# Attention output computed transposed: values stationary, probabilities moving as two fp32r parts

**Profiler page.** The page is one execution under the profiler, slowest core; times in us unless marked ns, Lnnn a source line. Parts: engine busy times, 40 slices in busy tenths (PEclk is TensorE's granted clock), DMA queues, the critical chain, the costliest instruction groups (busy, mean ns, idle before and its releaser), DMA issues.

```text
span 545.9 us, 11349 instructions
## 1 busy us (share of the span) xinstructions
PE 528.7 (97%) x4068; PEld 506.6 (93%) x4068; DVE 277.0 (51%) x926; ACT 166.7 (31%) x329; POOL 70.9 (13%) x59
## 2 busy tenths in 40 slices
PE   6899599999999999999999999999999999999997
PEld 5485397999999999999999999999999999999997
DVE  0443137463736555554647365555556473645542
ACT  0321145514233332415142333324151423332320
POOL 1352207020202020100202020202002020200000
PEclk9989899999999999999999999999999999999999
DMA  8497946154544535243545444352535454433403
GB/s 259 144 271 159 252 98 174 49 129 136 131 141 106 166 75 153 78 131 108 126 134 130 139 113 156 78 154 80 132 102 126 134 131 138 116 106 82 141 1 131
DMA packets 58631, 71.14 MB, mean 130 GB/s; under 512 B 4527, under 2 KB 46515, under 8 KB 58611
## 3 DMA queue, kind: packets, MB, share of 16 engines
q1 hardware_dynamic: 58611, 70.87, 47.1%
HBM read 30.22 MB, written 9.44 MB: 73 GB/s over the span
## 4 chain that ended last, share of the span: by engine, by line
PE 87%; SPq 6%; DMA 3%; ACT 2%; issue 1%; DVE 1%; POOL 0%; ACTq 0%; POOLq 0%
PE o_bank L472 26%; PE q_bank L378 23%; PE v_bank L431 19%; PE s_bank L418 6%; PE q_bank L392 5%; PE o_bank L448 4%; DMA raw_c<-in_wq 2%; SPq L332 1%; SPq L263 1%; DMA q_pack<-nm_lo 1%; PE s_bank L406 1%; PE o_bank L608 1%; PE v_bank L472 1%; SPq L257 1%; ACT wq_hi L799 1%
## 5 line engine op out<-in xcount | busy, mean ns | idle before, releaser
L431 PE MATMUL v_bank<-v_ext,probs 128*128 128x64 f32 x1024 | 129.0, 269 | 0.4 <-ACT probs L726 0.4
L431 PEld LDWEIGHTS v_bank<-v_ext,probs 128*128 128x128 f32 x1024 | 126.8, 192 | 0.6 <-ACT probs L726 0.6
L846 DVE TENSOR_REDUCE neg_max<-q_bank 128x3 f32<-128x360 f32 (+1 forms) x160 | 88.8, 555 | 56.3 <-PE q_bank L392 47.0
L378 PE MATMUL q_bank<-x_hi,wq_hi 128*117 128x256 f32 (+1 forms) x400 | 115.0, 288 | 2.2 <-DVE wq_lo L977 1.8
L726 ACT ACTIVATE probs<-s_bank 128x512 f32<-128x512 f32 x128 | 75.2, 603 | 131.8 <-PE s_bank L418 131.7
L378 PE MATMUL q_bank<-x_hi,wq_lo 128*117 128x256 f32 (+1 forms) x400 | 110.6, 285 | 0.0
L472 PE MATMUL o_bank<-wo_hi,ot_hi 128*128 128x288 f32 x310 | 92.8, 299 | 0.0
L833 DVE TENSOR_TENSOR q_lo<-q_bank,q_hi 117x256 fp32r<-117x256 f32 (+1 forms) x80 | 34.0, 425 | 115.2 <-ACT q_hi L712 115.2
L378 PE MATMUL q_bank<-x_lo,wq_hi 128*117 128x256 f32 (+1 forms) x320 | 91.2, 285 | 0.0
L472 PE MATMUL o_bank<-wo_lo,ot_hi 128*128 128x288 f32 x310 | 89.5, 295 | 0.0
L655 POOL TENSOR_TENSOR x_lo<-x_raw,x_hi 128x1024 fp32r<-128x1024 f32 x16 | 37.9, 2368 | 381.2 <-ACT x_hi L702 381.2
(11 more groups left out here) (105 smaller groups left out, 581.0 us busy)
## 6 DMA issues: line engine op xcount, KB each, us to landing
q_pack<-q_hi SPq DMA_DIRECT2D x96, 180.0 KB
resid<-in_x SPq DMA_DIRECT2D x16, 576.0 KB, 4.5
q_pack<-q_lo SPq DMA_DIRECT2D x48, 180.0 KB
out<-y SPq DMA_DIRECT2D x15, 576.0 KB, 3.3
x_raw<-in_xt SPq DMA_DIRECT2D x16, 512.0 KB, 4.4
x_raw<-in_xt SPq DMA_DIRECT2D x32, 64.0 KB, 3.8
k_pack<-q_pack SPq DMA_DIRECT2D x9, 180.0 KB
raw_a<-in_wk SPq DMA_DIRECT2D x4, 288.0 KB, 3.6
```

The source lines that it names most:

```text
L378: mm = pe.matmul(bank[0:m, 0:TOK], w[0:k, kk, at:at + m], x[0:k, kk, :], start=(n == 0), stop=(n == len(terms) - 1))
L431: mm = pe.matmul(v_bank[t][:, h % PAIRS, :], probs[:, k % RING, a, t * P:(t + 1) * P], v_ext[:, b, h, :], start=True, stop=True)
L846: nc.vector.reduce_max(neg_max[:, t, 0, h:h + heads], bank[:, :, 0:ENC], AX.X, negate=True)
```

**Starting point.**

- median of 3 runs: 546.24 us (543.98 to 546.98)
- profiled execution, own time / span: 547.75 / 545.9 us
- busy PE: 528.7 us, 97%
- busy DVE (VectorE): 277.0 us, 51%
- busy ACT (ScalarE): 166.7 us, 31%
- busy POOL (GpSimd): 70.9 us, 13%
- granted TensorE clock, mean: 0.987 of full speed
- DMA: 71.14 MB, mean 130 GB/s

**Computes.**

```python
lin = lambda x, W: jnp.einsum('bsd,ed->bse', x, W)
q = _heads(lin(hidden_states, Wq), HEADS)
k = _heads(lin(enc, Wk), HEADS);     v = _heads(lin(enc, Wv), HEADS)
kv = _heads(lin(vip, Wk_vip), HEADS); vv = _heads(lin(vip, Wv_vip), HEADS)
out = _sdpa(q, k, v).transpose(0, 2, 1, 3).reshape(b, sq, d)
vip_out = _sdpa(q, kv, vv).transpose(0, 2, 1, 3).reshape(b, sq, d)
return lin(out, Wo) + VIP_SCALE * lin(vip_out, Wo_vip) + residual
```

**Patch.** The values (high part in columns 0 to 35, the vip columns and the ones for the sums behind them, low part in columns 64 to 99) become the stationary side, and the probabilities move, 256 tokens at a time, once as high part and once as low part. ScalarE computes each exponential twice, as fp32 and rounded to fp32r, and GpSimd subtracts. The result has channels on partitions. ScalarE copies its 46 rows to SBUF, VectorE adds the rows of the low part, and transfers within SBUF bring heads, tails, vip rows and sums into the layout of the output projection. The reciprocals of the sums are split in two parts and spread over the partitions by matmuls with a 0/1 matrix (`pick`, a new input), VectorE multiplies, and the split into high and low parts goes to ScalarE and GpSimd. `divide`, `turn_o` and `turned` go. The probabilities have two buffers instead of three, x has one instead of two, the residual is added in place, the low part of Wo is computed in the second unit, and the orders of all engines are rewritten.

```diff
-    RING = 3
+    RING = 2
+    TURNS = 3
+    SUM_AT = HD
+    KEPT = HD + 2 + VIP
...
+            def bring_sums(j, b):
+                u = BATCHES * j + b
+                sp.wait_ge(kept, PAIRS * (u + 1))
+                reach(sp, recip_rdy, u)
+                sp.dma_start(r_sum, o_raw[SUM_AT:SUM_AT + 2, :, :]).then_inc(sums_in, 16)
+            def bring_heads(j, b, c):
+                u = BATCHES * j + b
+                sp.wait_ge(add_rdy, PAIRS * u + 2 * (c + 1))
+                if c % 2 == 0:
+                    reach(sp, otlo_rdy[c // 2], u)
+                sp.dma_start(o_all[:, c, :], o_raw[0:32, PACK * c:PACK * (c + 1), :]).then_inc(repacked, 16)
+            def bring_tails(j, b):
+                reach(sp, tail_rdy, BATCHES * j + b)
+                sp.dma_start(o_all[0:REST, FULL, :], o_raw[32:HD, :, :]).then_inc(repacked, 16)
+            def bring_vip(j, b):
+                reach(sp, otlo_rdy[2], BATCHES * j + b)
+                for half in range(2):
+                    place = half ^ b
+                    sp.dma_start(o_all[place * VROWS:(place + 1) * VROWS, KC, :],
+                                 o_raw[SUM_AT + 2:KEPT, half * PAIRS:(half + 1) * PAIRS, :]).then_inc(repacked, 16)
...
             def values(j, b, k):
                 u = BATCHES * j + b
-                pe.wait_ge(p_rdy, PAIRS * u + k + 1)
-                if k % (PAIRS // 2) == 0:
-                    reach(pe, on_rdy, 2 * BLK * u + BLK * (k // (PAIRS // 2)))
-                for t in range(BLK):
-                    for a in range(2):
-                        h = 2 * k + a
-                        mm = pe.matmul(v_bank[t][:, h % PAIRS, :], probs[:, k % RING, a, t * P:(t + 1) * P],
-                                       v_ext[:, b, h, :], start=True, stop=True)
+                reach(pe, add_rdy, PAIRS * u + k - 1)
+                pe.wait_ge(plo_rdy, PAIRS * u + k + 1)
+                for a in range(2):
+                    h = 2 * k + a
+                    for p in (p_hi, p_lo):
+                        mm = pe.matmul(v_bank[k % 2][0:VC, a, :], v_st[:, b, h, :], p[:, k % RING, a, :],
+                                       start=(p is p_hi), stop=(p is p_lo))
                 mm.then_inc(pv_ps, 1)
-            def turn_o(j, b, t, end=False):
...
+            def spread(j, b, i, end=False):
+                u = BATCHES * j + b
+                if i == 0:
+                    pe.wait_ge(rlo_rdy, u + 1)
+                if isinstance(u, int) and u == 0 and i < 2:
+                    pe.wait_ge(vwlo_rdy, 3 + i)
+                elif not end:
+                    reach(pe, *((mult_rdy, TURNS * u + 1) if i == 2 else (y_rdy, 4 * u - 1 + i)))
+                for half in range(2):
+                    c = 2 * i + half
+                    mm = pe.matmul(sel_bank[end][i][:, half * TOK:(half + 1) * TOK], pick[:, KC + b if c == KC else c, :], r_pair[:],
+                                   start=True, stop=True)
+                mm.then_inc(sel_ps, 1)
...
                 if not before:
                     pe.wait_ge(vvip_raw, 2)
                     turn_vip(v_flat[0], [(e * P, size(e)) for e in range(KC)], vvip_turned)
-                last_turn(0)
                 scores(j, b, 0)
+                queries(nj, nb, 1)
                 scores(j, b, 1)
-                queries(nj, nb, 1)
+                queries(nj, nb, 2)
                 if not before:
-                    pe.wait_ge(v_rdy, 4)
-                    pe.wait_ge(vext_const, 1)
+                    pe.wait_ge(vlo_rdy, 4)
+                    pe.wait_ge(vst_const, 1)
                     pe.wait_ge(vv_rdy, 2)
                 values(j, b, 0)
-                last_turn(1)
+                scores(j, b, 2)
+                queries(nj, nb, 3)
                 values(j, b, 1)
-                for k in (2, 3):
-                    scores(j, b, k)
-                    queries(nj, nb, k)
-                    values(j, b, k)
+                scores(j, b, 3)
+                last_spread(0)
+                last_spread(1)
+                queries(nj, nb, 4)
+                values(j, b, 2)
                 scores(j, b, 4)
-                queries(nj, nb, 4)
-                scores(j, b, 5)
+                last_spread(2)
                 if not before:
                     pe.wait_ge(kdiag1_rdy, PARTS)
                 guide(nj, nb, 0)
-                last_output(0, between=lambda: guide(nj, nb, 1))
+                guide(nj, nb, 1)
+                values(j, b, 3)
+                scores(j, b, 5)
                 guide(nj, nb, 2)
+                last_output(0, between=lambda: guide(nj, nb, 3))
                 values(j, b, 4)
-                guide(nj, nb, 3)
+                guide(nj, nb, 4)
                 scores(j, b, 6)
-                guide(nj, nb, 4)
-                values(j, b, 5)
                 guide(nj, nb, 5)
                 last_output(1, between=lambda: guide(nj, nb, 6))
+                values(j, b, 5)
                 guide(nj, nb, 7)
+                scores(j, b, 7)
                 guide(nj, nb, 8)
-                scores(j, b, 7)
                 values(j, b, 6)
                 guide(nj, nb, 9)
+                last_output(2, between=lambda: turn_max(nj, nb))
                 values(j, b, 7)
-                turn_max(nj, nb)
-                last_output(2)
                 last_output(3)
...
+            def low_probs(j, b, k):
+                u = BATCHES * j + b
+                pool.wait_ge(phi_rdy, PAIRS * u + k + 1)
+                nc.gpsimd.tensor_tensor(p_lo[:, k % RING], p_raw[:, k % RING], p_hi[:, k % RING], ALU.subtract).then_inc(plo_rdy, 1)
+            def low_heads(j, b, i):
+                u = BATCHES * j + b
+                pool.wait_ge(othi_rdy, TURNS * u + i + 1)
+                if i < 2:
+                    c = slice(2 * i, 2 * i + 2)
+                    nc.gpsimd.tensor_tensor(ot_lo[:, c], o_all[:, c], ot_hi[:, c], ALU.subtract).then_inc(otlo_rdy[i], 1)
+                else:
+                    nc.gpsimd.tensor_tensor(ot_lo[:, FULL], o_all[:, KC], ot_hi[:, KC], ALU.subtract).then_inc(otlo_rdy[i], 1)
...
+            def unit(j, b, last):
+                more, before = not (last and b == 1), has_last(j, b)
+                for k in range(PAIRS):
+                    low_probs(j, b, k)
+                    if second(j, b) and k < 3:
+                        split_wo(k)
+                    if k == 3:
+                        if second(j, b):
+                            split_wo(3)
+                            split_wo(4)
+                        if before:
+                            for i in range(TURNS):
+                                low_heads(*last_unit(j, b), i)
+                    if not last and k == 4:
+                        split_x(j + 1, b, 0)
+                    if not last and k == 5:
+                        split_x(j + 1, b, 1)
+                        split_x(j + 1, b, 2)
...
-                nc.scalar.activation(probs[:, k % RING], s_bank[k % 2][:], ACT.Exp, scale=SCALE).then_inc(p_rdy, 1)
-            def turned(j, b, t, half, end=False):
...
+                nc.scalar.activation(p_raw[:, k % RING], s_bank[k % 2][:], ACT.Exp, scale=SCALE)
+                nc.scalar.activation(p_hi[:, k % RING], s_bank[k % 2][:], ACT.Exp, scale=SCALE).then_inc(phi_rdy, 1)
+            def keep(j, b, k):
+                u = BATCHES * j + b
+                act.wait_ge(pv_ps, PAIRS * u + k + 1)
+                if k == 0:
+                    reach(act, repacked, REPACKS * u)
+                    reach(act, sums_in, 16 * u)
+                nc.scalar.copy(o_raw[:, 2 * k:2 * k + 2, :], v_bank[k % 2][0:KEPT]).then_inc(kept, 1)
+            def split_inverse(j, b):
+                u = BATCHES * j + b
+                act.wait_ge(recip_rdy, u + 1)
+                reach(act, sel_ps, TURNS * u)
+                if isinstance(u, int) and u == 0:
+                    act.wait_ge(pair_zero, 1)
+                nc.scalar.copy(r_pair[0:2 * HEADS], r_inv).then_inc(rhi_rdy, 1)
+            def high_heads(j, b, i):
+                u = BATCHES * j + b
+                act.wait_ge(mult_rdy, TURNS * u + i + 1)
+                reach(act, y_ps, 4 * u)
+                nc.scalar.copy(ot_hi[:, 2 * i:2 * i + 2], o_all[:, 2 * i:2 * i + 2]).then_inc(othi_rdy, 1)
...
                 next_queries(0)
-                if more:
-                    last_turned(0)
                 exponentials(j, b, 0)
-                if not more:
-                    last_turned(0)
+                next_queries(1)
                 exponentials(j, b, 1)
-                next_queries(1)
-                last_turned(1)
-                for k in (2, 3, 4):
-                    exponentials(j, b, k)
-                    next_queries(k)
-                    if not before and k > 2:
-                        split_wo(k - 3)
-                exponentials(j, b, 5)
+                next_queries(2)
+                keep(j, b, 0)
+                exponentials(j, b, 2)
```

(230 more changed lines are left out.)

368 lines of the change are left out of this document (161 added, 207 removed).

**Forecast.** TensorE was taken to bound the steady loop: 546 - 56 saved + 24 waits + 6 exposed end + 4 Wo split = 524 us, taken as 518 us since waits may be smaller; 8 in 10 between 500 and 542 us.

**After the run.** Change in run time: +35.6%.

The changed kernel takes 740.08 us (739.86 to 742.37, 4 runs) against 546.58 us of the kernel before: ratio 1.3557, 95% interval 1.3512 to 1.3603. It is slower by about 194 us.

What follows compares the result with a forecast made beforehand.

Steps and rivals of the forecast that it cites:

- the transfers of heads and sums: Added transfers in each unit: they have some 9 us before their use and should hide.
- TensorE bounds the loop: Steady loop, period 29.95 us a unit: matmuls almost end to end, so PE columns taken away shorten the time directly.
- The saving of 3.5 us a unit: TensorE, each unit: 8.0 us of matmuls removed, about 4.5 us added; 56 us saved over 16 units if PE stays full.
- 1.5 us of new waits a unit: TensorE, each unit: value groups wait for two exponentials and a subtraction, about 2.4 us; new waits 24 us in all.
- The rival that I named: ScalarE and VectorE, in lockstep over two value banks and two probability buffers, pace units at 31.5 us: 572 us; slower 0.12.
- The forecast 6 us for the exposed end: Last unit: its copy, addition, transfers and reciprocal are exposed, adding about 6 us.
- The late split of Wo: GpSimd: splitting Wo late, beside the probabilities, costs about 4 us once.
- the sum of 524 us: Whole kernel: 546 - 56 + 24 + 6 + 4 = 524 us, lowered to 518 us because the waits may be smaller.

**Why the prediction was wrong.**

**The outcome and its cause.** I forecast 518 us, faster; the changed kernel takes 740.1 us against 546.6 us. The main cause is not in the new value path at all. The change also moved the load of the residual in the one transfer queue from ahead of the packing transfers of the next unit's queries to behind them. There it stands behind twelve transfers, of which nine alone take 8.2 us to issue, and is issued 22 us after the unit's first queries start, where the kernel before issued it after 4 us. It lands 6 us later, and VectorE stands 8.6 us at the output's addition; the maxima behind it in its order stand too, and TensorE 8.8 us for them, followed by output matmuls 0.24 instead of 0.13 us apart, at a granted clock of 0.50. With the two calls put back in their old order and nothing else, the changed kernel took 591.7 us: 148 of the 194 us lost. With the load moved behind the packing in the kernel before, and nothing else, it took 748.0 us instead of 547.9 us.

**The step that failed: the sum had no term for it.** The prediction counted instructions of every engine, and of the transfers said that "the transfers of heads and sums have some 9 us before their use and should hide". Those were the added ones. The moved one got none: in the queue's program, in a place that the printed diff leaves out, the two calls change places. The kernel before shows what that costs: 0.8 us of issue for each packing transfer, the last of them over at 326.5 us, and the first part of the output ready at 319.9 us of the same unit. From these numbers a load behind the packing is issued more than 6 us too late, and with the 4.5 us that it takes to land it comes some 11 us late (an estimate). The Trainium skill, page "DMA: Bandwidth & Descriptors", section "Anatomy of one DMA — SWDGE (gpsimd) path", says of transfers issued on the GpSimd path that any semaphore wait happens on the issuing sequencer before dispatch. This queue is SyncE's, and the trace agrees: the load, which needed nothing from the packing, was issued at 413.4 us, right behind the last of the twelve, though the first three had been issued by 403.1 us and the other nine waited until 404.8 us for the last low part of the queries.

**TensorE bounds the loop: right for the kernel before, wrong after it.** Its busy share, 97% before, fell to 71%. Even with the load put back TensorE was busy for 175.4 of 200 us, against 199.8 us before.

**The saving of 3.5 us a unit: sizes right, and still not had.** The forecast took 8.0 us of value and transpose matmuls out of a unit and put 4.5 us in. Four value matmuls took 0.47 us (forecast 0.48) in place of 0.84 us. The addition took 0.69 us and ScalarE's copy 0.58 us, as forecast; GpSimd's low part took 1.31 us against 1.19 us.

**1.5 us of new waits a unit: mis-sized.** The forecast unit was 29.95 - 3.5 + 1.5 = 28.0 us. With the load put back the 13 units from 125.8 us on take 31.3 us each (31.8 us is the mean over 15, with the long second one), so the waits come to 31.3 - 26.5 = 4.8 us. TensorE's idle time shows 3.9 us of them (24.6 us in 200 us), most of it for VectorE: maxima 2.3 us and the split reciprocals 1.2 us a unit; where the other 0.9 us lies no row says. I compared each engine's busy time with the unit (20 of 26.5 us) and found none over it; but VectorE's new additions sit between the maxima, and TensorE has only two banks for the rough scores to run ahead in. With the additions done on 8 of 256 tokens only the unit fell from 31.8 to 30.75 us, which is 1.05 us; no run shows what the rest would take. With one exponential in place of two, which I had counted as the risk, it fell by 0.06 us, and with a copy in place of the reciprocal the time stayed the same (592.6 against 591.7 us).

**The rival that I named** had ScalarE and VectorE in lockstep over two banks and two buffers at 31.5 us a unit, 572 us. Without the residual's stall the unit is indeed 31.3 to 31.8 us, but that agreement is luck as far as ScalarE goes: with half its exponentials removed the unit changed by 0.06 us. VectorE's part is shown by the smaller additions, 1.05 us. No run gave a third bank or buffer; in 200 us of that trace TensorE waits for low probabilities 0.3 us a unit and never for a value bank.

**The ends.** The forecast 6 us for the exposed end was too small. Behind the last maxima the changed kernel needs 18 us more than before, with the load put back too (56.4 against 38.1 us). The trace shows there waits of TensorE for low probabilities and reciprocals with no query work between, and output matmuls 0.24 us apart. With the load put back the granted clock was 0.52 from 543 to 557 us, and a group of 17 and one of 34 output matmuls took 4.4 and 7.0 us, where the kernel before took 2.3 and 4.5 us at a clock of 1.00: 4.6 of the 18 us. No run undid the rest, so how it divides stays open. The late split of Wo has no run of its own either; with the load put back the second unit is 35.6 us long, 4 us more than later ones, which is the size that was forecast.

**What the misses add up to.** With the load put back the kernel misses the forecast of 518 us by 74 us. By an estimate from these numbers the waits make some 50 us of that (3.3 us in each of 15 units) and the end 12 us; 6 us are what I had taken off the sum of 524 us, and some 6 us are left over.

**What to carry to other kernels.**

When a diff rewrites the order of a transfer queue, place every transfer in time, and the unchanged ones first: when its issue can come behind the waits and issues ahead of it, when it lands, and when its reader stands ready. A late load stops its reader and all that stands behind the reader in the same engine's order. And before spending a saving of the busiest engine, compare the others not by their busy share but by the stretch in which they must hand over, here a maximum for every rough score tile.

**What the runs showed of the hardware.**

Issuing a packing transfer of 180 KB within SBUF holds the queue for at least 0.78 us (median 0.78 or 0.82 us, at most 1.8 us for the groups of nine), and in the changed kernel 27 transfers a unit go through one queue. The Trainium skill, page "DMA: Bandwidth & Descriptors", section "Issuing engines are not separate DMA queues", calls the time to initiate a DMA usually small beside the DMA itself. That holds for the residual's load, 0.40 us of issue and 6.0 us from issue to landing. For the packing transfers it does not, and the measurement decides: each takes 0.8 us to issue, nine take 8.2 us, and at the highest rate of that stretch, 262 GB/s, 180 KB would move in 0.7 us (an estimate; no row gives their landing).

A reciprocal of 32x256 elements takes 1.74 us on VectorE, where a copy of the same size takes 0.29 us (median of 16; one took 1.51 us). And a subtraction with both inputs in SBUF, of that size, varies threefold (durations in ns, least, median, most; changed kernel with the load put back):

```profile
L1032 DVE TENSOR_TENSOR r_pair<-rows,r_pair x16: 415/756/1297, 105.6 to 570.7; 32x256 fp32r<-32x256 f32 x16
```
```profile
263.35 1.28 POOL L750 TENSOR_TENSOR p_lo<-p_raw,p_hi 128x512 fp32r<-128x512 f32 x1 [1.66 <-ACT p_hi L853]
...
264.11 0.80 DVE L1032 TENSOR_TENSOR r_pair<-rows,r_pair 32x256 fp32r<-32x256 f32 x1
```

The one shown, of 0.80 us, begins while GpSimd subtracts and ends 0.28 us after it. So do all 15 that begin during a GpSimd subtraction: each ends 0.27 or 0.28 us after the GpSimd instruction that it began beside, however long that still runs, and the only one that meets none takes 0.41 us. The Trainium skill, page "SBUF — State Buffer", section "Who interferes with whom", states that a VectorE instruction with two SBUF inputs contends with a GpSimd instruction that reads SBUF. The trace agrees. The additions with one input in PSUM stay at 0.69 us in all 128 (692 to 695 ns).
